# Cross attention and a routed feed-forward layer on one core: moments of the first x by ScalarE, a one-pass threshold mask, a bit-trick deviation, slots and the last pair moved

**Trace summary.** The page is one execution under the profiler, slowest core; times in us unless marked ns, Lnnn a source line. Parts: engine busy times, 40 slices in busy tenths (PEclk is TensorE's granted clock), DMA queues, the critical chain, the costliest instruction groups (busy, mean ns, idle before and its releaser), DMA issues.

```text
span 532.3 us, 9434 instructions
## 1 busy us (share of the span) xinstructions
PE 456.3 (86%) x2794; PEld 256.3 (48%) x2795; DVE 348.6 (65%) x981; ACT 233.6 (44%) x410; POOL 168.9 (32%) x218
## 2 busy tenths in 40 slices
PE   5201778999999999899997999999999999999970
PEld 2100443445444444454444666666666666666630
DVE  4898989999999999936975555555556533323310
ACT  5563367337933793264543544434444322222210
POOL 2100140016100620071005355554455544544431
PEclk9655679999999999899997999999999999999975
DMA  8700450024502340227449677787777454545441
GB/s 277 228 1 1 158 179 1 1 79 134 126 1 79 99 61 1 80 84 92 135 127 243 192 184 176 184 190 185 204 190 182 80 81 83 86 84 89 91 63 20
DMA packets 39006, 60.55 MB, mean 114 GB/s; under 512 B 8233, under 2 KB 18729, under 8 KB 38962
## 3 DMA queue, kind: packets, MB, share of 16 engines
q0 software_dynamic: 10384, 23.38, 25.5%
q1 hardware_dynamic: 26514, 36.61, 21.9%
q10 hardware_dynamic: 2064, 0.02, 0.2%
HBM read 37.68 MB, written 22.30 MB: 113 GB/s over the span
## 4 chain that ended last, share of the span: by engine, by line
PE 55%; DVE 32%; issue 5%; POOL 3%; DMA 2%; ACT 1%; SPq 0%; DVEq 0%; POOLq 0%; ACTq 0%
PE bank L1066 4%; PE bank L1064 4%; PE bank L1065 4%; PE bank L1040 4%; PE bank L1042 4%; PE bank L1043 4%; PE bank L1041 4%; PE bank L1044 4%; PE bank L1045 4%; DVE stats L1144 4%; PE bank L1026 3%; DVE below L1185 3%; PE bank L1053 2%; PE bank L853 2%; DVE top L1261 2%
## 5 line engine op out<-in xcount | busy, mean ns | idle before, releaser
L534 POOL DMA_INDIRECT out_dram<-xb,sidx x35 | 55.9, 1597 | 87.2 <-ACT xb L793 77.1
L906 PE MATMUL bank<-xT,W 128*128 128x512 f16 x176 | 67.7, 385 | 2.8 <-DVE sgt L1365 2.8
L1492 DVE TENSOR_TENSOR hS<-bank,hS 128x384 f16<-128x384 f32 x35 | 19.5, 558 | 74.1 <-ACT hS L785 74.1
L907 PE MATMUL bank<-xT,W 128*128 128x512 f16 x176 | 67.4, 383 | 0.0
L908 PE MATMUL bank<-xT,W 128*128 128x512 f16 x176 | 67.2, 382 | 0.0
L779 ACT ACTIVATE sgt<-bank 128x352 f32<-128x352 f32 x35 | 16.2, 464 | 91.3 <-PE bank L1045 91.3
L793 ACT ACTIVATE xb<-bank,wcol 128x512 f32<-128x512 f32 x35 | 24.1, 687 | 57.3 <-PE bank L1066 57.3
L1487 DVE SCALAR_TENSOR_TENSOR xb<-bank,sgt 128x352 f32<-128x352 f32 x35 | 18.4, 525 | 40.3 <-ACT sgt L779 40.2
L1040 PE MATMUL bank<-W,xT 128*128 x140 | 44.3, 316 | 0.3 <-issue 0.2
L1043 PE MATMUL bank<-W,xT 128*128 x140 | 44.3, 317 | 0.0
L1042 PE MATMUL bank<-W,xT 128*128 x140 | 44.3, 317 | 0.0
(11 more groups left out here) (237 smaller groups left out, 1024.6 us busy)
## 6 DMA issues: line engine op xcount, KB each, us to landing
xn_dram<-W SPq DMA_DIRECT2D x16, 256.0 KB, 3.3
out_dram<-W POOLq DMA_DIRECT2D x12, 256.0 KB, 5.8
stage<-L_ffn_down_w_in SPq DMA_DIRECT2D x12, 256.0 KB, 4.1
sim<-L_ffn_down_w_in SPq DMA_DIRECT2D x12, 256.0 KB, 3.6
stage<-L_ffn_gate_w_in SPq DMA_DIRECT2D x16, 176.0 KB, 3.8
stage<-L_ffn_up_w_in SPq DMA_DIRECT2D x16, 176.0 KB, 4.5
sim<-L_ffn_gate_w_in SPq DMA_DIRECT2D x16, 176.0 KB, 3.4
sim<-L_ffn_up_w_in SPq DMA_DIRECT2D x16, 176.0 KB, 4.6
```

Of the source, the lines that this page charges most:

```text
L906: pe.matmul(o, wh, xT[:, 0, c, :], start=(c == 0), stop=False)
L907: pe.matmul(o, wh, xT[:, 1, c, :], start=False, stop=False)
```

**Old kernel.**

- median of three runs: 534.27 us (534.08 to 534.41)
- the profiled execution's own time, its span: 534.28 us, 532.3 us
- mean granted TensorE clock: 0.924 of full speed
- PE, PEld, DVE, ACT, POOL busy: 456.3, 256.3, 348.6, 233.6, 168.9 us
- chain that ended last, by engine: PE 55%, DVE 32%, issue 5%, POOL 3%, DMA 2%, ACT 1%
- PE busy in 0 to 58 us, DVE busy there: 17.77 us, 45.72 us
- PE busy in 260 to 480 us: 216.00 us of 220

**Task.**

```python
def attention(h, adj_raw, Wq, Wk, gamma_raw):      # h: ctx (4, 512, 128), adj_raw: layernorm(x) (4, 512, 512)
    Q = (h @ Wq.T).reshape(b, n, 4, 32).transpose(0, 2, 1, 3)
    K = (h @ Wk.T).reshape(b, n, 4, 32).transpose(0, 2, 1, 3)
    sim = jnp.einsum('bhnd,bhmd->bnm', Q, K) / (sqrt(32) * 4)
    k = max(1, int(n * 0.3))                         # 153
    threshold = jax.lax.top_k(sim, k)[0][:, :, -1:]
    A = jax.nn.sigmoid(sim) * (sim >= threshold)
    A = (A + jnp.swapaxes(A, -1, -2)) * 0.5
    gamma = jax.nn.sigmoid(gamma_raw)
    return (1.0 - gamma) * adj_raw + gamma * A

def ffn(hidden):                                     # 2048 tokens of 512, 8 experts, 2 per token
    logits = x @ router_w.T
    topk_w, topk_idx = jax.lax.top_k(softmax(logits), 2)     # weights then normalised to sum 1
    moe_out = sum over experts e: combine[:, e] * (silu(x @ gate_w[e]) * (x @ up_w[e]) @ down_w[e])
    shared = silu(x @ s_gate_w + s_gate_b) * (x @ s_up_w + s_up_b) @ s_down_w + s_down_b
    return moe_out + shared

x = x + attention(ctx_512, layernorm(x), ...)
x = x + ffn(layernorm(x))
```

**Modification.** ScalarE takes the sum of x's rows in the first batch and then the sum of the squared differences from the mean, where VectorE took both with its statistics instruction. The scores are stored times 2^-10. The deviation of the scores, with which the probes start, comes from a shift and an add on the bits of the variance by VectorE instead of a power by GpSimd. The first two score statistics of the next batch are taken ahead of the normalisation. The values at or below the upper end are picked by one instruction per tile, (sim > end) subtracted from sim, and the accumulated recount of two tiles is gone. Two conditions are added to the flag: the largest value below equals the end, and a variance over a bound. The low parts of the router's weights and of a bias row go from the second probe to the wait of the check, gamma's parts and the first batch's layer norm to the fourth probe. The slot numbers are read ahead of the last shared hidden chunk. Low parts of the first expert are spread otherwise. The blocks behind the branch close their pair inside it.

```diff
@@ -32,6 +32,9 @@
 ACT_TILES = 2
 START_Z = 0.52
 SLOPE = 185.0
+UNIT = 2.0 ** -10
+WIDE = 9.0e-4
+HALF_BITS = 0x1FBD1DF5
@@ -97,7 +100,7 @@
 
 
 FIRST_AT = [0, 2, 2, 2, 1, 0, 0]
-FIRST_LOW = [0, 0, 2, 2, 2, 1]
+FIRST_LOW = [0, 0, 2, 2, 0, 3]
 SECOND_AT = [2, 2, 2, 1]
 BLOCK_UNITS = 2
 assert sum(FIRST_AT) == sum(FIRST_LOW) == PER_EXPERT
...
@@ -496,21 +504,14 @@
             pool.tensor_copy(iota16, iota).then_inc(s_const, 1)
 
         for b in range(NB):
-            if b == 0:
-                power(0)
-            power(3 * b + 1)
+            power(2 * b)
             pool.wait_ge(s_bad, b + 1)
             pool.partition_all_reduce(bad[:, 1:2], bad[:, 0:1], P, bass.bass_isa.ReduceOp.max).then_inc(s_badr, 1)
-            power(3 * b + 2)
+            power(2 * b + 1)
             xn_lo(b, 0)
             xn_lo(b, 1)
             xn_lo(b, 2)
-            if b == 0:
-                xn_lo(b, 3)
-            if b + 1 < NB:
-                power(3 * b + 3)
-            if b:
-                xn_lo(b, 3)
+            xn_lo(b, 3)
             if b == NB - 1:
                 routing_constants()
             if b:
@@ -551,22 +552,24 @@
         pool.wait_ge(s_x2, 1)
         gather(2, 0)
 
-        def step(j, m, p, fetch=True):
+        def step(j, m, p, fetch=True, alone=False):
             if fetch:
                 pool.wait_ge(s_x2, j + 2)
                 gather(j + 3, 1 - p)
             if isinstance(j, int) and j == 0:
                 add_shared(NB - 1, TB - 1, ylasts[TB - 1])
-            else:
+            elif not alone:
                 scatter(j - 1, m if p else m - 1, 1 - p)
 
+        def close(j):
+            scatter(j, j // 2, j % 2)
+
         def finish(j):
-            scatter(j, j // 2, j % 2)
             for i in range(2):
                 pool.wait_ge(d_sc[i], 16 * ((j + 2 - i) // 2))
                 pool.wait_ge(d_xg[i], 16 * ((min(j + 3, BLOCKS - 1) + 2 - i) // 2))
 
-        run_blocks(pool, used, step, finish)
+        run_blocks(pool, used, step, close, finish)
 
     @block.scalar
     def _(act):
@@ -617,14 +620,14 @@
             if b:
                 act.wait_ge(s_AT, TB * b)
                 act.wait_ge(s_x1, TB * (b - 1) + t + 1)
-            act.activation(sim[:, t, :], bank[t % 2][:, :], ACT.Copy).then_inc(s_simc, 1)
+            act.activation(sim[:, t, :], bank[t % 2][:, :], ACT.Copy, scale=UNIT).then_inc(s_simc, 1)
 
         def sig_scores(b, t):
             g = TB * b + t
             act.wait_ge(s_simc, g + 1)
             if b:
                 act.wait_ge(s_A, g - TB + 1)
-            act.activation(sigs[t], sim[:, t, :], ACT.Sigmoid, scale=1.0 / ((C / HEADS) ** 0.5 * HEADS)).then_inc(s_sigA, 1)
+            act.activation(sigs[t], sim[:, t, :], ACT.Sigmoid, scale=1.0 / ((C / HEADS) ** 0.5 * HEADS * UNIT)).then_inc(s_sigA, 1)
 
         def sh_sig(b, q):
             n = SC * b + q
@@ -681,6 +684,21 @@
                 act.wait_ge(d_y[t], 16 * b)
             act.activation(dst, bank[4 + t][:, :], ACT.Copy, scale=1.0 / HW).then_inc(s_y, 1)
 
+        def x_total(t):
+            act.wait_ge(d_x[0], 16)
+            if t > 1:
+                act.wait_ge(s_xsum, t - 1)
+            act.activation(sgt[:, t % 2, :], xs[0][:, t, :], ACT.Copy, accum_out=x_sum[:, 0, t:t + 1]).then_inc(s_xsum, 1)
+
+        def x_mean():
+            act.wait_ge(s_xsum, TB)
+            act.activation(x_sum[:, 1, :], x_sum[:, 0, :], ACT.Copy, scale=-1.0 / D).then_inc(s_xsum, 1)
+
+        def x_square(t):
+            act.wait_ge(s_xsum, TB + max(t, 1))
+            act.activation(sgt[:, t % 2, :], xs[0][:, t, :], ACT.Square, bias=x_sum[:, 1, t:t + 1],
+                           accum_out=x_sum[:, 2, t:t + 1]).then_inc(s_xsum, 1)
+
         context_T(0)
         early_hi(0)
         early_hi(1)
@@ -690,11 +708,19 @@
         for t in range(TB):
             scores(0, t)
             early_hi(4 + t)
+        for t in range(TB):
+            x_total(t)
         count(0, 0)
-        small_inputs()
+        x_mean()
+        x_square(0)
+        x_square(1)
         def first_batch():
-            for it in range(1, PROBES):
-                count(0, it)
+            count(0, 1)
+            x_square(2)
+            x_square(3)
+            count(0, 2)
+            small_inputs()
+            count(0, 3)
             apply_ln(0)
             split_some(SC)
             for t in range(TB):
...
@@ -1085,16 +1114,19 @@
             routed_up(j, p, at)
             if first_block:
                 shared_down(NB - 1, TB - 1)
-            else:
+            elif not alone:
                 routed_down(j - 1, 1 - p, where(j - 1))
 
         routed_x(0, 0, 0)
 
-        def finish(j):
+        def close(j):
             routed_hT(j, j % 2)
             routed_down(j, j % 2, where(j))
 
-        run_blocks(pe, used, step, finish)
+        def finish(j):
+            pass
+
+        run_blocks(pe, used, step, close, finish)
 
     @block.vector
     def _(dve):
@@ -1135,6 +1167,9 @@
                                      rwT[:, :, 0:E], ALU.mult, ALU.subtract)
             dve.scalar_tensor_tensor(tail_lo[32:33, :], ysh[0:1, 1, :], HW, tail_lo[0:1, :], ALU.mult, ALU.subtract).then_inc(s_rw, 1)
             dve.tensor_scalar(biasS[:, 1, :], bias[:, 1, :], XW, None, ALU.mult)
+
+        def gamma_parts():
+
             dve.wait_ge(s_gam, 1)
             dve.tensor_scalar(gam[:, 2:3], gam[:, 1:2], -1.0, 1.0, ALU.mult, ALU.add)
             link(dve.tensor_scalar(gam[:, 3:4], gam[:, 1:2], 0.5, None, ALU.mult))
@@ -1144,35 +1179,40 @@
                 last = dve.bn_stats(stats[:, t, :], src[:, t, :])
             return last
 
-        def variance(src, n, eps, wait=True, tiles=range(TB)):
+        def variance(src, eps, tiles=range(TB)):
 
             link(row_stats(src, tiles))
             for t in range(TB):
                 last = dve.bn_aggr(mv[:, t, :], stats[:, t, :])
             link(last)
             dve.tensor_scalar(pw[:, 0, :], mv[:, :, 1], eps, None, ALU.add).then_inc(s_var, 1)
-            if wait:
-                dve.wait_ge(s_rstd, n + 1)
-
-        def threshold_start(b):
-            for t in range(TB - 1):
+
+        def score_stats(b, tiles):
+
+            for t in tiles:
                 dve.wait_ge(s_simc, TB * b + t + 1)
-                row_stats(sim, [t])
+                last = dve.bn_stats(sim_stats[:, t, :], sim[:, t, :])
                 if b == 0:
                     weight_lo(4 + t)
-            dve.wait_ge(s_simc, TB * (b + 1))
-            variance(sim, 3 * b, 1e-30, False, [TB - 1])
+            return last
+
+        def threshold_start(b):
+
+            link(score_stats(b, range(TB) if b == 0 else range(2, TB)))
+            for t in range(TB):
+                last = dve.bn_aggr(sim_mv[:, t, :], sim_stats[:, t, :])
+            link(last)
             if b:
                 dve.wait_ge(d_x[b % 2], 16 * (b // 2 + 1))
                 row_stats(xs[b % 2], range(0, 2))
-            else:
-                weight_lo(7)
-            dve.wait_ge(s_rstd, 3 * b + 1)
-
-            link(dve.tensor_tensor(dif[:, 0, :], mv[:, :, 1], rstd[:, :], ALU.mult))
-            dve.scalar_tensor_tensor(probe[:, 0, :], dif[:, 0, :], START_Z, mv[:, :, 0], ALU.mult, ALU.add)
-            dve.scalar_tensor_tensor(lo_[:, 0, :], dif[:, 0, :], START_Z - 1, mv[:, :, 0], ALU.mult, ALU.add)
-            dve.scalar_tensor_tensor(hi_[:, 0, :], dif[:, 0, :], START_Z + 1, mv[:, :, 0], ALU.mult, ALU.add)
+            link(dve.tensor_scalar(spread[:, 0, :], sim_mv[:, :, 1], 1e-36, None, ALU.max))
+            half = spread[:, 1, :].bitcast(I32)
+            link(dve.tensor_scalar(half, spread[:, 0, :].bitcast(I32), 1, None, ALU.logical_shift_right))
+            link(dve.tensor_scalar(half, half, HALF_BITS, None, ALU.add))
+            std = spread[:, 1, :]
+            dve.scalar_tensor_tensor(probe[:, 0, :], std, START_Z, sim_mv[:, :, 0], ALU.mult, ALU.add)
+            dve.scalar_tensor_tensor(lo_[:, 0, :], std, START_Z - 1, sim_mv[:, :, 0], ALU.mult, ALU.add)
+            dve.scalar_tensor_tensor(hi_[:, 0, :], std, START_Z + 1, sim_mv[:, :, 0], ALU.mult, ALU.add)
             for end, count in ((lo_, MIDDLE + SLOPE), (hi_, MIDDLE - SLOPE)):
                 dve.memset(end[:, 1, 0:TB - ACT_TILES], count)
                 last = dve.memset(end[:, 1, TB - ACT_TILES:TB], 2 * count - S)
...
@@ -1197,11 +1237,12 @@
                 layer_norm_x(b)
             if b and it == 3:
                 shared_hidden(b - 1, 0)
-            if b == 0 and it == 0:
-                dve.wait_ge(d_x[0], 16)
-                variance(xs[0], 1, EPS, False)
-            if b == 0 and it == 1:
-                small_parts()
+            if b == 0 and it == 2:
+                dve.wait_ge(s_xsum, 2 * TB + 1)
+                dve.tensor_scalar(pw[:, 0, :], x_sum[:, 2, :], 1.0 / D, EPS, ALU.mult, ALU.add).then_inc(s_var, 1)
+            if b == 0 and it == 3:
+                gamma_parts()
+                layer_norm_x(0)
```

(94 more changed lines are left out.)

**Predicted.** VectorE was taken to bound the first batch and TensorE's idle time to limit the last two. Savings of 5.5 + 5 + 4 + 2.5 = 17 us off 534.27 gave 517.3 us, range 513 to 524.

**After the run.** Run time went down by 2.6%.

The changed kernel took 520.12 us (519.84 to 520.4) beside 534.34 us for the kernel before in the same runs: ratio 0.9737, 95% interval 0.9718 to 0.9755, so 2.6% or 14.2 us faster. The profiled execution's span fell from 532.3 to 518.5 us.

What follows compares the result with a forecast made beforehand.

Steps and rivals of the forecast that it cites:

- half of the 17 us lost: Slow end of the forecast range: 524 us if the engines' handoffs absorb half of the 17 us saving.
- First batch: VectorE is the chain there; moving x's statistics to ScalarE and dropping search passes should save 5.5 us.
- moments of x: First batch: x's four statistics with aggregation and epsilon, 3.0 us, leave VectorE for ScalarE, which waits there anyway.
- only move: First batch: the small weights' low parts, about 1.2 us, move from a probe to the check.
- The search pass: Threshold search: each tile loses one 512-column pass, 0.49 or 0.75 us, two tiles each, 2.5 us per batch.
- Batches 1 to 3: Later batches: VectorE loses 2.5 us each and the power's queueing 4 us each; 5 us counted for all three.
- The limit for the last two: Last two batches: TensorE nearly always busy, so no more than its idle 2.2 and 3.3 us can come out.
- more slack: Batch 1 (the second) was said to have more slack because TensorE starts late; no separate size given.
- the power on GpSimd: Later batches: the scores' power no longer queues on GpSimd, put at 4 us per batch before TensorE's limit.
- Routing step: Early slot numbers remove TensorE's 2.6 and 0.5 us waits for gathered rows and about 1 us low clock: 4 us.
- End: Last pair closed ahead of the branch: 1.9 us of issue and some slow-clock matmuls go, 2.5 us.
- The way to slower: Approximate deviation or a new condition sends a batch to exact search: about 106 us more, 623 us in all.

**Why the prediction was right in the sum and wrong in one step.**

The main cause of the 14.2 us is that VectorE's chain in the first four batches got shorter: 7.0 us in the first and 8.1 us in the three after it. The end gave 2.1 us more, and the routing step took 3.3 us back. The forecast was 517.3 us, between 513 and 524; the time was 520.12 us. That the sum came so near is in part luck: the routing step missed by 7.3 us, and the batches, forecast 4.6 us too low, made up for most of it. The bounds were not worked out either: half of the 17 us lost would have been 525.8 us, not 524.

1. **First batch, forecast 5.5 us, measured 7.0.** The step put the moments of x (its mean and variance) at 3.0 us and the dropped search passes at 2.5; the trace shows 2.7 (the first probe took from 19.76 to 21.51 us, before from 20.84 to 25.29) and 2.4. With the moments alone back on VectorE the kernel took 523.4 us, 3.3 us more, so this batch's time reaches the end in full. Two sizes were missed. The first probe started 1.1 us earlier, which was left out of the sum: some 0.8 us of it lie behind the last statistic of the scores, where VectorE had waited 0.95 us for GpSimd's power and now makes the deviation itself by a shift and an add; the other 0.25 us were there before that. This was not put back by itself. And the small weights' low parts (of a weight split into two fp16 parts, the second), said to "only move", are free where they went: probe 2 got 1.1 us shorter without them, while the stretch from the end of the search to the mask, which now holds them, stayed at 4.6 us (4.54 before, 4.58 after). VectorE had idled 1.0 us there, waiting for its sequencer to read the flag and take the branch. In the new kernel the low parts run in that time: the last starts at 43.44 us and the mask at 43.52.

2. **The search pass, forecast 2.5 us per batch, measured 2.4 in the first.** In two tiles a pass of 0.49 us and one of 0.69 us became one of 0.75 us, in the other two a pass of 0.75 us and one of 0.69 us did; from one tile to the next it is 0.47 and 0.73 us less. The Trainium skill, VectorE: DVE Perf Modes, section "The perf-mode tier table", states that a tensor_scalar on fp32 in SBUF runs at twice the basic rate and a tensor_tensor at the basic rate; the trace agrees in direction, with 0.49 us for the one-source pass over 512 columns beside 0.69 us for the addition of two tensors. The new instruction, which takes two tensors, is no faster than the slower of the two passes that it replaced, so the gain is about the other one.

3. **Batches 1 to 3 (the second to the fourth), forecast 5 us, measured 8.1.** The limit for the last two was read rightly to within 0.3 us: the forecast allowed them no more than TensorE's idle 2.2 and 3.3 us, and side by side they gave 2.2 and 3.6 us (the granted clock in the last was 0.97 before and 1.00 after). The term that was mis-sized is the sum: 5 us for three batches is less than the 5.5 us of idle time in two, and the second batch, which was said to have more slack, stood in it at nothing; it gave 2.3 us in this trace. The forecast named the dropped pass and the power on GpSimd as causes. With the old two passes back in these three batches the kernel took 525.8 us, 5.7 us more, and TensorE waited 4.4 us for the masked scores again: the pass carried most of it. With the power back on GpSimd it took 521.6 us (519.7 to 523.8), which does not tell a cost of 0 from one of 3 us; VectorE waited 0.9 us for it in one batch. A third cause was not named: with the next batch's first two score statistics ahead of the normalisation, VectorE no longer waits 1.0 us per batch there for GpSimd's other power. What that gave by itself is not shown.

4. **Routing step, forecast 4 us gained, measured 3.3 us lost.** This is the step that failed. The forecast looked at the slot numbers alone: they came early, the gather landed in time, and the waits of 2.6 and 0.5 us for it were gone. But other waits stood right behind those. With the slots early and the old spread of the low parts, the kernel took 516.95 us, the one with slots and spread both in their old places 517.16 us, so the early slots gained no more than can be told from nothing; from the last up matmul to the first gate matmul the stage took 17.2 us with early slots, 18.3 with late ones and 18.0 in the kernel before, each in one trace. What held it at 17.2 was ScalarE, which made its high parts only after an output copy at 264.07 us, and the copy of block 0's rows by VectorE behind them, for which TensorE waited 1.9 us. And the forecast passed over the other line of the diff in this place, the spread of the low parts. With no low part behind the fifth chunk of the shared expert, the two that free the staging places (buffers into which the weights are loaded) started 6.7 us behind the last up matmul instead of 1.5 us, the next weights were loaded as much later, and the copy of block 0's rows stood behind four low parts, three of which waited for those loads. TensorE idled 5.9 us and the stage took 21.2 us. So the spread cost about 3 us with the slots early. The Trainium skill, TensorE: Matmul & The Clock Gate, section "Architectural detail: the array is 16× 32×32, not 1× 128×128", states that the queues of ScalarE and VectorE are strictly first in, first out; the trace agrees: the copy's input had been made by transposes that started at 266.27 us, and the copy ran at 271.96, behind a low part of 270.61.

5. **End, forecast 2.5 us, measured 2.1.** The 1.9 us of issue ahead of the last transposes went, and the last matmuls kept the full clock (1.00 from 500 to 503 us, before 0.50 from 514 to 519). With the pair closed behind the branch again the kernel took 522.2 us, 2.1 us more. The matmuls themselves gained 4.3 us here, but the last scatter now waits for the landing of the one ahead of it and starts 2.8 us behind the copy that it needs instead of 0.9, which takes the rest.

6. **The way to slower** was an exact search for a batch, sent by the rougher deviation or one of the two new conditions. It did not come: in the first batch VectorE's stretch from flag to mask is 4.0 us in the trace after and 4.1 us before, and the kernel as a whole is 14 us shorter, where one such search was put at 106 us more.

**What to carry to other kernels.**

Before a small piece of work is moved on an engine that works in order, ask what it releases: here two conversions of 1.3 us together freed the staging places, and with them 5 us later the kernel lost about 3 us, as the next loads and all that waits for those came later too. Where two engines run nearly level, the idle time of the second one is the gain to expect from a shorter first, and it can be had whole (5.7 us in two batches beside 5.5 us of idle time). Work put into the time in which an engine waits for its own sequencer to read a flag was free here (1.1 us).

**What the runs showed of the hardware that was not expected.**

An earlier full clock did not make the second batch faster. Busy time by stretch (length, PE, PEld, DVE, ACT, POOL, granted clock, DMA share, GB/s), first the kernel after, then the one with the old spread of the low parts, then the one with the last pair closed behind the branch; they differ in nothing that runs by then:

```profile
65.00:70.00 5.00, 4.79 (x42) 2.32 (x43) 4.69 (x23) 2.83 (x8) 1.01 (x1) 0.50 0.89 245
...
75.00:80.00 5.00, 4.78 (x25) 2.25 (x22) 4.62 (x22) 3.89 (x8) 0.00 (x0) 1.00 0.00 2
80.00:85.00 5.00, 4.60 (x22) 2.12 (x23) 4.76 (x15) 4.62 (x8) 0.00 (x0) 1.00 0.00 0
```

```profile
65.00:70.00 5.00, 5.00 (x52) 2.74 (x53) 4.65 (x25) 2.82 (x9) 1.01 (x1) 1.00 0.87 254
...
75.00:80.00 5.00, 1.74 (x11) 0.89 (x8) 4.62 (x22) 3.66 (x8) 0.00 (x0) 1.00 0.00 2
80.00:85.00 5.00, 4.83 (x15) 1.91 (x16) 4.72 (x16) 4.85 (x8) 0.00 (x0) 0.66 0.00 0
```

```profile
65.00:70.00 5.00, 5.00 (x47) 2.50 (x48) 4.65 (x25) 2.82 (x9) 1.01 (x1) 0.69 0.86 248
...
75.00:80.00 5.00, 2.88 (x16) 1.39 (x14) 4.62 (x23) 3.62 (x8) 0.00 (x0) 1.00 0.01 2
80.00:85.00 5.00, 4.87 (x23) 2.27 (x24) 4.72 (x16) 4.89 (x8) 0.00 (x0) 1.00 0.00 0
```

In the first, TensorE ran at 0.50 of its clock (1.2 GHz) from 65 to 70 us and then waited only 0.6 us for VectorE's product, which started at 79.6 us. In the second it had the full 2.4 GHz there, was done sooner, idled 3.4 us for that product (79.4 us), and worked at a mean of 0.66 from 80 to 85 us. It reached the first transposes of the second batch's masked scores 1.5 us later (98.3 us against 96.8), and the last ones of the fourth batch 1.4 us later (204.2 against 202.8). In the third it idled 2.3 us, kept 1.00 from 80 to 85 us, and was not late (96.5 us). All three went on behind the product at 80.1 to 80.4 us, so the idle time itself did not cost the 1.5 us; the lower clock behind it in the second trace did.

Single traces of kernels that are alike up to that point thus lie 1.5 us apart. The 2.3 us that the second batch gave in the trace above are uncertain by that much and more: in the trace with the old spread the stretch from its first scores to those of the third batch is 56.7 us, where the kernel before took 56.4. And the 3.7 us between the spans of these two traces (518.5 and 514.8) contain the 1.4 us against the old spread; how the executions without a trace ran is not shown.
